# Backward pass of a test-time-trained GELU layer: the normal distribution function as g over z, multiplied by GpSimd, and g turned one step ahead

## The chip, the cores and the metric

The kernel runs on one core of a Trainium2 chip. The metric is the device time of one execution in microseconds; the time before is 13243.92 us, the median of three runs (13230.94 to 13251.06). The engines are called PE (the matrix engine), ACT (the scalar engine, which evaluates the activation functions), DVE (the vector engine), POOL (GpSimd) and SP (which issues the transfers).

## The reference, cut to what matters

The model has two layers. Layer 0 (convolutions, windowed attention, a gated unit, twice) is not touched. Layer 1 takes the image x (2 x 64 channels x 256 x 256 pixels), adapts a small two-layer network to it by two steps of gradient descent, and applies it:

```python
def _modifier(params, x):
    w1, gn_w, gn_b, w2 = params
    h = jnp.einsum('bchw,oc->bohw', x, w1)          # 128 hidden channels
    ...                                             # group norm: h -> z = h * scale + bias
    h = _gelu(h)                                    # exact GELU: g = z * Phi(z)
    return jnp.einsum('bohw,co->bchw', h, w2)
loss_fn = lambda ps: _surprise(_modifier(ps, feat) + feat, running_mean, running_var)
for _ in range(INNER_STEPS - 1):                    # 3 - 1 = 2 steps
    grads = jax.grad(loss_fn)(params)
    moms = ...; params = ...
```

The backward pass needs the derivative of the exact GELU, Phi(z) + z * phi(z), with Phi the distribution function and phi the density of the normal distribution. It then needs two sums over all pixels for the weights' gradients: x with dh (the gradient at the hidden layer) and y with g, where y here is the gradient at the output.

## The kernel before, in words

The function `backward` runs once in each of the two steps of descent. An image is cut into strips of 8 row pairs and a strip into 4 units of 2; with two images a strip makes 8 units, and 16 strips make 128 units for each pass, 256 for both. A unit is a tile of 128 hidden channels by 2 x 512 pixels. Each engine has a written-out order of one "step" for each unit, and semaphores between the engines are all that sets the time. Step u works on several units at once: its front half on unit u, its back half on unit v = u - 3; tiles with four buffers (`g`, `z`, `zz`, `den`, `gz`) hold the units between.

The order within a step before the change:

- PE: `pd` (line 2416: the product of w2 with y of unit v), `g` of unit v turned into the two halves of the PSUM tile `pt` (line 2402, the helper `turn`; all turns have that line and go by their source tile), `ph` (line 2235: the hidden product of unit u, in one buffer), y turned into half 0, x turned into half 1, `dh` turned into both halves, `py` (line 2449: the output product of unit u), and last the 32 small products of lines 2460 and 2461 into `ps_e`. Every turn into a half of `pt` waits until the copy of the half's last content is done.
- ACT: copies of turned g (line 2470), Gelu from `ph` to `g` (line 2485), copies of turned y and x (line 2475), z from `ph` by Identity, copy of the second half of turned dh, z squared from `ph` to `zz`, `den` = zz + 1e-30 (line 2508). In every second step, the odd one, two Exp (line 2513) turn two units of `zz` into the density; ACT then loads another function table before them and loads the old one before the next Gelu.
- POOL: for unit u - 2, z = density * z (line 2526) and `gz` = gz + z (line 2530); for unit u, `xb` (line 2538) and `gz` = g * z (line 2542).
- DVE: dh of unit v (line 2561), y of unit u - 1 (line 2570), the reciprocal of `den` of unit u - 1 in two halves (lines 2581 and 2588) with the copy of the first half of turned dh between them (line 2585), and then line 2591:

```python
nc.vector.scalar_tensor_tensor(gz[:, r, :, :], gz[:, r, :, :], TINY / 2, den[:, r, :, :],
                               ALU.add, ALU.mult)
```

So Phi is (g * z + 0.5e-30) / (z * z + 1e-30): the product on POOL, the reciprocal and the second product on DVE. Steps with an even index follow one with Exp; "E" below is such a step and "O" the odd one.

Of the kernel before, what the change touches and what calls it, by code (L numbers as in the profile page):

```python
# [31 lines left out]
TINY = 1e-30  # L32
# [11 lines left out]
def constants():  # L44
# [21 lines left out]
        "tiny": np.full((P, 1), TINY),  # L66
# [1688 lines left out]
def layer1(nc, I, sem, sbt, pst, clear, c, IMG, STAT, out):  # L1755
# [32 lines left out]
        h_done gelu_ready z_ready zz_ready den_ready gz_ready density_ready tail_ready inverse_ready phi_ready  # L1788
# [545 lines left out]
def backward(nc, sbt, pst, clear, c, S, allsems, x_in, prm, w1t, w2n, sc, bi, ab, dhs, acct):  # L2334
# [7 lines left out]
    names = """h_done gelu_ready z_ready zz_ready den_ready gz_ready density_ready tail_ready inverse_ready phi_ready  # L2342
# [23 lines left out]
    with ExitStack() as ctx:  # L2366
# [11 lines left out]
        gt = sbt(ctx, "gt", [P, 2, 4, HID])  # L2378
# [7 lines left out]
        with nc.Block() as block:  # L2386
# [12 lines left out]
            def _(pe):  # L2399
# [5 lines left out]
                def step(s, i, real):  # L2405
# [5 lines left out]
                    if back:  # L2411
                        pe.wait_ge(S["y_ready"], v + DONE)
                        pe.wait_ge(S["dh_ready"], v - 1 + DONE)
                        for par in range(2):
                            hp = slice(64 * par, 64 * par + 64)
                            mm = nc.tensor.matmul(pd[:, par, :], w2n[hp, :], ys[hp, r, :], start=True, stop=True)
                        mm.then_inc(S["d_done"], 1)
                        pe.wait_ge(S["copied_d0"], v - 1 + DONE)
                        turn(g[:, r, 0, :], 0, "turned_g0")
                        pe.wait_ge(S["copied_d1"], v - 1 + DONE)  # L2420
                        if not real(LAG + 1):
                            pe.wait_ge(S["copied_x"], u - 1 + DONE)
                        turn(g[:, r, 1, :], 1, "turned_g1")
                    if front:
                        pe.wait_ge(S["zz_ready"], u - 1 + DONE)
                        hidden_on_pe(nc, pe, S, u, s, n, k, w1t, xs, ph)
# [18 lines left out]
                    if front:  # L2445
# [5 lines left out]
                        mm.then_inc(S["y_done"], 1)  # L2451
                    if back:
# [4 lines left out]
                        for b in range(4):  # L2457
                            for par in range(2):
                                ends = dict(start=(kv + par + b == 0), stop=(kv == UNITS - 1 and par == 1 and b == 3))
                                nc.tensor.matmul(pe_[0:64, :], xt[:, r, b, par, :], dt[:, par, b, :], **ends)  # L2460
                                mm = nc.tensor.matmul(pe_[64:128, :], yt[:, b, par, :], gt[:, par, b, :], **ends)  # L2461
# [5 lines left out]
            def _(act):  # L2467
# [10 lines left out]
                def step(s, i, real):  # L2478
# [5 lines left out]
                    def affine(dst, func, name):  # L2484
                        nc.scalar.activation(dst[:, i % RING, :, :], ph[:, :, :], func, bias=bi[:, n:n + 1],  # L2485
                                             scale=sc[:, n:n + 1]).then_inc(S[name], 1)

                    if back:
                        act.wait_ge(S["ef_done"], v - 1 + DONE)
                        copy_hidden(v, gt[:, 0, :, :], 0, "g0")  # L2490
                        copy_hidden(v, gt[:, 1, :, :], 1, "g1")
                    if front:
                        act.wait_ge(S["h_done"], u + DONE)
                        act.wait_ge(S["turned_g1"], u - RING + DONE)
                        act.wait_ge(S["dgelu_ready"], u - RING + DONE)
                        affine(g, ACT.Gelu, "gelu_ready")
                    if back:
                        copy_channels(v, yt[:, :, :, :], 0, "y")
                    if front:
                        act.wait_ge(S["ef_done"], u - RING + DONE)  # L2500
                        copy_channels(u, xt[:, i % RING, :, :, :], 1, "x")
                        affine(z, ACT.Identity, "z_ready")
                    if back:
                        copy_hidden(v, dt[:, 1, :, :], 1, "d1")
                    if front:
                        affine(zz, ACT.Square, "zz_ready")
                        act.wait_ge(S["zz_ready"], u + DONE)
                        nc.scalar.activation(den[:, i % RING, :, :], zz[:, i % RING, :, :], ACT.Identity, bias=c("tiny")  # L2508
                                             ).then_inc(S["den_ready"], 1)
                        if i % 2 == 1:  # L2510
                            act.wait_ge(S["den_ready"], u + DONE)
                            for j in ((i - 1) % RING, i % RING):
                                nc.scalar.activation(zz[:, j, :, :], zz[:, j, :, :], ACT.Exp, bias=c("log_peak"),  # L2513
                                                     scale=-0.5).then_inc(S["density_ready"], 1)
# [4 lines left out]
            def _(pool):  # L2519
                def step(s, i, real):  # L2520
                    u = s * BODY + i
                    if real(2):
                        w, r = u - 2, (i - 2) % RING
                        pool.wait_ge(S["density_ready"], w + DONE)
                        pool.wait_ge(S["gz_ready"], w + DONE)
# [6 lines left out]
                    if real(0):  # L2532
                        n, k = place(i)
                        if k == 0:
# [5 lines left out]
                        pool.wait_ge(S["z_ready"], u + DONE)  # L2540
                        pool.wait_ge(S["dh_ready"], u - RING + DONE)
                        nc.gpsimd.tensor_tensor(gz[:, i % RING, :, :], g[:, i % RING, :, :], z[:, i % RING, :, :], ALU.mult  # L2542
                                                ).then_inc(S["gz_ready"], 1)
# [4 lines left out]
            def _(dve):  # L2548
                def step(s, i, real):
# [37 lines left out]
                    if real(1):  # L2587
                        nc.vector.reciprocal(den[:, r, 1, :], den[:, r, 1, :]).then_inc(S["inverse_ready"], 1)  # L2588
                        dve.wait_ge(S["inverse_ready"], w + DONE)
                        dve.wait_ge(S["gz_ready"], w + DONE)  # L2590
                        nc.vector.scalar_tensor_tensor(gz[:, r, :, :], gz[:, r, :, :], TINY / 2, den[:, r, :, :],  # L2591
                                                       ALU.add, ALU.mult).then_inc(S["phi_ready"], 1)
# [30 lines left out]
```

## Time and profile before

| | |
|---|---|
| median of three runs | 13243.92 us |
| the profiled execution's own time | 13238.77 us |
| its span, first to last instruction | 13236.9 us |
| busy share of the span | PE 88%, DVE 59%, ACT 47%, POOL 26% |
| mean granted clock of PE | 0.955 of full |
| the two backward passes, about | 9639 to 11079 us, 11463 to 12889 us |

The shares are means over a dozen stages. A row of windows gives the stretch, its length, the busy time of PE, PEld (weight loads), DVE, ACT and POOL, the granted clock of PE, and the DMA engines' share and GB/s. The change is in the backward passes alone, about 22% of the span, so the profile is to be read there. A row of a timeline gives the start in us, the length in us, the engine, line and operation, the written and read tiles, and in brackets how long the engine sat idle before and what ended it. Rows merged into one ("x4") give the length of all of them. A group of "lines" gives the busy time in us, the mean length in ns, and after the second bar the idle time in front of it. PE's products are pipelined and overlap, so their cost here is the distance from start to start.

### The profile page before, as it was taken

The page shows a single profiled execution, that of the slowest core. Times are in us where ns is not written, and L with a number is a line of the kernel's source. Part 1 is how long each engine was busy: PE and PEld are TensorE (multiplying, and loading weights), DVE is VectorE, ACT ScalarE, POOL GpSimd, SP SyncE. Part 2 cuts the span into 40 slices and gives each one's busy share as a digit, 9 for nine tenths or more (in the row PEclk, how much of TensorE's full clock was granted, in tenths as well). Part 3 has the DMA queues.
Part 4 walks back from the last instruction along what each step waited for, and adds up shares of the span by engine and source line. Part 5 has one row for each costly group of instructions (what it writes and reads, how often), then busy time and mean ns, then how long its engine had stood idle before and what let it go on. Part 6 is the DMA issues. An engine that isn't in the chain of part 4 may idle for free. (4 is left out here: it accounts for less than half of the span.)

```text
span 13236.9 us, 172983 instructions
## 1 busy us (share of the span) xinstructions
PE 11684.4 (88%) x61006; PEld 5768.3 (44%) x61006; DVE 7745.5 (59%) x8677; ACT 6213.2 (47%) x8062; POOL 3398.7 (26%) x2078
## 2 busy tenths in 40 slices
PE   7989999899899799899998998998878887788878
PEld 4544444345433255444443363336245553255542
DVE  3445555324555444455552265552589996699992
ACT  2435555204422144355550062222578885688875
POOL 2320000000123233100000002220067773277760
PEclk9999999999999899999999999999989998999999
DMA  4543232697633255423228894333200001200006
GB/s 123 170 150 80 77 86 72 154 226 265 227 106 110 80 159 167 123 76 87 75 72 206 199 328 147 113 106 136 103 27 25 22 25 52 72 22 25 22 16 203
DMA packets 999941, 1499.88 MB, mean 113 GB/s; under 512 B 93424, under 2 KB 887088, under 8 KB 897200
## 3 DMA queue, kind: packets, MB, share of 16 engines
q1 hardware_dynamic: 931504, 1428.12, 36.1%
q10 hardware_dynamic: 68096, 67.12, 1.6%
q8 instruction: 225, 3.69, 0.1%
q14 instruction: 116, 0.95, 0.0%
HBM read 839.98 MB, written 655.10 MB: 113 GB/s over the span
## 5 line engine op out<-in xcount | busy, mean ns | idle before, releaser
L1210 DVE TENSOR_REDUCE a_mx<-ps_p 128x16 f32<-128x1024 f32 x1024 | 1255.3, 1226 | 1240.8 <-PE ps_p L1091 1240.5
L1173 ACT ACTIVATE a_pr<-ps_k 128x1024 f32<-128x1024 f32 x1024 | 992.3, 1021 | 827.7 <-PE ps_k L1111 793.4
L1091 PE MATMUL ps_p<-a_kb,a_q 64*128 64x256 f32 x8192 | 1168.0, 403 | 210.4 <-DVE a_mx L1210 208.2
L1091 PEld LDWEIGHTS ps_p<-a_kb,a_q 64*128 64x128 f32 x8192 | 727.4, 187 | 1088.5 <-DVE a_mx L1210 714.8
L1368 PE MATMUL ps_l<-l_v,l_band 128*128 128x512 f32 x2560 | 1109.7, 595 | 99.1 <-DMA l_v<-V 96.5
L532 POOL TENSOR_TENSOR g_xd<-g_xs 128x1280 f32<-128x1280 f32 x64 | 149.5, 2336 | 3441.7 <-DMA g_x<-X 3441.7
L1683 ACT ACTIVATE g_ge<-g_xc,dwb 128x1024 f32<-128x1024 f32 x256 | 280.0, 1140 | 1548.3 <-DVE g_xc L1702 1548.3
L2581 DVE RECIPROCAL den<-den 128x512 f32<-128x512 f32 x256 | 855.1, 3340 | 2.2 <-ACT den L2508 2.2
L2588 DVE RECIPROCAL den<-den 128x512 f32<-128x512 f32 x256 | 853.9, 3336 | 0.0
L1521 ACT ACTIVATE x_sq<-ps_c 128x512 f32<-128x512 f32 x256 | 152.9, 597 | 1465.2 <-PE ps_c L1486 1465.2
L1368 PEld LDWEIGHTS ps_l<-l_v,l_band 128*128 128x128 f32 x2560 | 485.1, 190 | 723.9 <-issue 704.5
L2235 PE MATMUL ps_h<-xs,w1t 64*128 64x512 f32 x2560 | 724.5, 649 | 76.1 <-DMA xs<-IMG 71.6
L2526 POOL TENSOR_TENSOR z<-zz,z 128x1024 f32<-128x1024 f32 x256 | 639.4, 2498 | 360.2 <-ACT zz L2513 360.2
L2402 PE MATMUL ps_t<-cst,dh 128*128 128x128 f32 x2048 | 344.0, 320 | 389.3 <-ACT yt L2475 389.3
L2460 PEld LDWEIGHTS ps_e<-dt,xt 128*64 128x64 f32 x4096 | 541.4, 157 | 320.1 <-issue 161.9
L2542 POOL TENSOR_TENSOR gz<-g,z 128x1024 f32<-128x1024 f32 x256 | 604.2, 2360 | 282.8 <-ACT z L2485 282.8
L2460 PE MATMUL ps_e<-dt,xt 128*64 128x128 f32 x4096 | 577.9, 302 | 91.1 <-DVE dt L2585 88.0
L2530 POOL TENSOR_TENSOR gz<-gz,z 128x1024 f32<-128x1024 f32 x256 | 603.1, 2356 | 168.9 <-DVE gz L2591 158.7
L1399 DVE TENSOR_TENSOR l_a<-ps_l,l_a 128x512 f32<-128x512 f32 x256 | 176.9, 691 | 750.5 <-PE ps_l L1368 750.2
L1111 PE MATMUL ps_k<-a_qm,a_kb 32*128 32x512 f32 x4096 | 583.9, 640 | 6.1 <-ACT a_pr L1173 6.1
L2308 ACT ACTIVATE g<-ps_h,bi,sc 128x1024 f32<-128x1024 f32 x384 | 457.0, 1203 | 277.8 <-PE ps_h L2235 277.2
L2461 PE MATMUL ps_e<-gt,yt 128*64 128x128 f32 x4096 | 577.9, 302 | 0.0
(364 smaller groups left out, 24162.7 us busy)
## 6 DMA issues: line engine op xcount, KB each, us to landing
xs<-IMG SPq DMA_DIRECT2D x192, 1024.0 KB, 4.7
AO<-a_ao SPq DMA_DIRECT2D x128, 1024.0 KB, 7.5
g_xs<-XH SPq DMA_DIRECT2D x64, 1280.0 KB, 6.0
X<-p_x SPq DMA_DIRECT2D x64, 1024.0 KB
XH<-p_xh SPq DMA_DIRECT2D x64, 1024.0 KB, 3.9
V<-p_v SPq DMA_DIRECT2D x64, 1024.0 KB, 3.9
a_xs<-XH SPq DMA_DIRECT2D x64, 1024.0 KB, 9.9
l_v<-V SPq DMA_DIRECT2D x256, 256.0 KB, 11.3
```

Of the source, the lines that this page charges most:

```text
L1091: mm = nc.tensor.matmul(pp[:, k, t, :], q[rows_of, i % 4, px], kb[rows_of, i % 4, :, :].rearrange("p h k -> p (h k)"), start=True, stop=True)
L1111: mm = nc.tensor.matmul(pk[:, j % 2, j // 2, :], kb[rows_of, i % 4, 2 * (j % 2):2 * (j % 2) + 2, :].rearrange("p h k -> p (h k)"), qm[rows ...
L1173: nc.scalar.activation(pr[:, h, pair, :, :], pk[:, pair, :, :], ACT.Exp).then_inc(S["probs_ready"], 1)
L1210: nc.vector.reduce_max(mx[:, i % 2, 2 * g:2 * g + 2, :, 8].rearrange("p t (k h) -> p k t h", k=2), pp[:, :, :, :].rearrange("p k t (h c) - ...
L1368: mm = nc.tensor.matmul(out, matrix(x), source(x), start=(x == 0), stop=(x == 4))
L2235: mm = nc.tensor.matmul(ph[:, par, :], w1t[hp, :], xs[hp, n, UNIT * k:UNIT * k + UNIT, :], start=True, stop=True)
L2460: nc.tensor.matmul(pe_[0:64, :], xt[:, r, b, par, :], dt[:, par, b, :], **ends)
L2526: nc.gpsimd.tensor_tensor(z[:, r, :, :], zz[:, r, :, :], z[:, r, :, :], ALU.mult).then_inc(S["tail_ready"], 1)
L2530: nc.gpsimd.tensor_tensor(gz[:, r, :, :], gz[:, r, :, :], z[:, r, :, :], ALU.add).then_inc(S["dgelu_ready"], 1)
L2542: nc.gpsimd.tensor_tensor(gz[:, i % RING, :, :], g[:, i % RING, :, :], z[:, i % RING, :, :], ALU.mult).then_inc(S["gz_ready"], 1)
L2581: nc.vector.reciprocal(den[:, r, 0, :], den[:, r, 0, :])
L2588: nc.vector.reciprocal(den[:, r, 1, :], den[:, r, 1, :]).then_inc(S["inverse_ready"], 1)
```

## The change

Phi becomes g * (1 / (z + 1e-12)), where g itself is taken as Gelu(z + 1e-12). ACT first writes z from `ph` and then, waiting for it, takes Gelu of z from SBUF with the lift as bias; `den` is z plus the lift and `zz` the square of z, both read from SBUF too. PE's `ph` is therefore read by one activation and waits for z of the unit before in place of zz. DVE keeps the two halves of the reciprocal and loses line 2591. POOL multiplies g by the reciprocal for unit u - 2, at the head of its step, in place of g * z for unit u at its end. The turn of g leaves its place between `pd` and `ph`: PE now turns g of unit v + 1 after `py`, ahead of the 32 small products of unit v; ACT copies it after zz at the end of its step, ahead of the Exp, into one of two buffers of `gt`.

```diff
-TINY = 1e-30
+LIFT = 1e-12
...
         dh = sbt(ctx, "dh", [P, 2, 2, COLS])
         xt = sbt(ctx, "xt", [P, RING, 4, 2, 64])
         yt = sbt(ctx, "yt", [P, 4, 2, 64])
-        gt = sbt(ctx, "gt", [P, 2, 4, HID])
+        gt = sbt(ctx, "gt", [P, 2, 2, 4, HID])
         dt = sbt(ctx, "dt", [P, 2, 4, HID])
         ph = pst(ctx, "ps_h", [P, 2, COLS])
         pd = pst(ctx, "ps_d", [P, 2, COLS])
@@ -2415,14 +2415,8 @@
                             hp = slice(64 * par, 64 * par + 64)
                             mm = nc.tensor.matmul(pd[:, par, :], w2n[hp, :], ys[hp, r, :], start=True, stop=True)
                         mm.then_inc(S["d_done"], 1)
-                        pe.wait_ge(S["copied_d0"], v - 1 + DONE)
-                        turn(g[:, r, 0, :], 0, "turned_g0")
-                        pe.wait_ge(S["copied_d1"], v - 1 + DONE)
-                        if not real(LAG + 1):
-                            pe.wait_ge(S["copied_x"], u - 1 + DONE)
-                        turn(g[:, r, 1, :], 1, "turned_g1")
                     if front:
-                        pe.wait_ge(S["zz_ready"], u - 1 + DONE)
+                        pe.wait_ge(S["z_ready"], u - 1 + DONE)
                         hidden_on_pe(nc, pe, S, u, s, n, k, w1t, xs, ph)
                     if back:
                         pe.wait_ge(S["copied_g0"], v + DONE)
@@ -2449,6 +2443,17 @@
                             mm = nc.tensor.matmul(py[64 * par:64 * par + 64, :], prm[:, 64:128], g[:, i % RING, par, :],
                                                   start=True, stop=True)
                         mm.then_inc(S["y_done"], 1)
+                    if real(LAG - 1):
+                        rg = (i - LAG + 1) % RING
+                        if back:
+                            pe.wait_ge(S["copied_d0"], v + DONE)
+                        pe.wait_ge(S["gelu_ready"], v + 1 + DONE)
+                        turn(g[:, rg, 0, :], 0, "turned_g0")
+                        if back:
+                            pe.wait_ge(S["copied_d1"], v + DONE)
+                        else:
+                            pe.wait_ge(S["copied_x"], u + DONE)
+                        turn(g[:, rg, 1, :], 1, "turned_g1")
                     if back:
                         pe.wait_ge(S["copied_d0"], v + DONE)
                         pe.wait_ge(S["copied_d1"], v + DONE)
@@ -2458,7 +2463,7 @@
                             for par in range(2):
                                 ends = dict(start=(kv + par + b == 0), stop=(kv == UNITS - 1 and par == 1 and b == 3))
                                 nc.tensor.matmul(pe_[0:64, :], xt[:, r, b, par, :], dt[:, par, b, :], **ends)
-                                mm = nc.tensor.matmul(pe_[64:128, :], yt[:, b, par, :], gt[:, par, b, :], **ends)
+                                mm = nc.tensor.matmul(pe_[64:128, :], yt[:, b, par, :], gt[:, kv % 2, par, b, :], **ends)
                         mm.then_inc(S["ef_done"], 1)
                 steps(pe, step)
@@ -2481,37 +2486,36 @@
                     n, k = place(i)
                     front, back = real(0), real(LAG)
-                    def affine(dst, func, name):
-                        nc.scalar.activation(dst[:, i % RING, :, :], ph[:, :, :], func, bias=bi[:, n:n + 1],
-                                             scale=sc[:, n:n + 1]).then_inc(S[name], 1)
-
+                    if front:
+                        act.wait_ge(S["h_done"], u + DONE)
+                        act.wait_ge(S["dgelu_ready"], u - RING + DONE)
+                        nc.scalar.activation(z[:, i % RING, :, :], ph[:, :, :], ACT.Identity, bias=bi[:, n:n + 1],
+                                             scale=sc[:, n:n + 1]).then_inc(S["z_ready"], 1)
+                        act.wait_ge(S["z_ready"], u + DONE)
+                        act.wait_ge(S["turned_g1"], u - RING + DONE)
+                        nc.scalar.activation(g[:, i % RING, :, :], z[:, i % RING, :, :], ACT.Gelu, bias=c("lift")
+                                             ).then_inc(S["gelu_ready"], 1)
                     if back:
                         act.wait_ge(S["ef_done"], v - 1 + DONE)
-                        copy_hidden(v, gt[:, 0, :, :], 0, "g0")
-                        copy_hidden(v, gt[:, 1, :, :], 1, "g1")
-                    if front:
-                        act.wait_ge(S["h_done"], u + DONE)
-                        act.wait_ge(S["turned_g1"], u - RING + DONE)
-                        act.wait_ge(S["dgelu_ready"], u - RING + DONE)
-                        affine(g, ACT.Gelu, "gelu_ready")
-                    if back:
                         copy_channels(v, yt[:, :, :, :], 0, "y")
                     if front:
                         act.wait_ge(S["ef_done"], u - RING + DONE)
                         copy_channels(u, xt[:, i % RING, :, :, :], 1, "x")
-                        affine(z, ACT.Identity, "z_ready")
+                        nc.scalar.activation(den[:, i % RING, :, :], z[:, i % RING, :, :], ACT.Identity, bias=c("lift")
+                                             ).then_inc(S["den_ready"], 1)
                     if back:
                         copy_hidden(v, dt[:, 1, :, :], 1, "d1")
                     if front:
-                        affine(zz, ACT.Square, "zz_ready")
+                        nc.scalar.activation(zz[:, i % RING, :, :], z[:, i % RING, :, :], ACT.Square
+                                             ).then_inc(S["zz_ready"], 1)
+                    if real(LAG - 1):
+                        copy_hidden(v + 1, gt[:, (i - LAG + 1) % 2, 0, :, :], 0, "g0")
+                        copy_hidden(v + 1, gt[:, (i - LAG + 1) % 2, 1, :, :], 1, "g1")
+                    if front and i % 2 == 1:
                         act.wait_ge(S["zz_ready"], u + DONE)
-                        nc.scalar.activation(den[:, i % RING, :, :], zz[:, i % RING, :, :], ACT.Identity, bias=c("tiny")
-                                             ).then_inc(S["den_ready"], 1)
-                        if i % 2 == 1:
-                            act.wait_ge(S["den_ready"], u + DONE)
-                            for j in ((i - 1) % RING, i % RING):
-                                nc.scalar.activation(zz[:, j, :, :], zz[:, j, :, :], ACT.Exp, bias=c("log_peak"),
-                                                     scale=-0.5).then_inc(S["density_ready"], 1)
+                        for j in ((i - 1) % RING, i % RING):
+                            nc.scalar.activation(zz[:, j, :, :], zz[:, j, :, :], ACT.Exp, bias=c("log_peak"),
+                                                 scale=-0.5).then_inc(S["density_ready"], 1)
                 steps(act, step)
@@ -2521,8 +2525,13 @@
                     u = s * BODY + i
                     if real(2):
                         w, r = u - 2, (i - 2) % RING
+                        pool.wait_ge(S["inverse_ready"], w + DONE)
+                        pool.wait_ge(S["gelu_ready"], w + DONE)
+                        pool.wait_ge(S["dh_ready"], w - RING + DONE)
+                        pool.sem_inc(S["xb_free"], 1)
+                        nc.gpsimd.tensor_tensor(gz[:, r, :, :], g[:, r, :, :], den[:, r, :, :], ALU.mult
+                                                ).then_inc(S["phi_ready"], 1)
                         pool.wait_ge(S["density_ready"], w + DONE)
-                        pool.wait_ge(S["gz_ready"], w + DONE)
                         nc.gpsimd.tensor_tensor(z[:, r, :, :], zz[:, r, :, :], z[:, r, :, :], ALU.mult
                                                 ).then_inc(S["tail_ready"], 1)
                         pool.wait_ge(S["tail_ready"], w + DONE)
@@ -2537,10 +2546,6 @@
                         pool.sem_inc(S["xb_free"], 1)
                         nc.gpsimd.tensor_scalar(as_rows(xb[:, i % 2, :]), rows(xs, n, k), ab[:, 1:2], ab[:, 0:1],
                                                 ALU.mult, ALU.add).then_inc(S["xb_ready"], 1)
-                        pool.wait_ge(S["z_ready"], u + DONE)
-                        pool.wait_ge(S["dh_ready"], u - RING + DONE)
-                        nc.gpsimd.tensor_tensor(gz[:, i % RING, :, :], g[:, i % RING, :, :], z[:, i % RING, :, :], ALU.mult
-                                                ).then_inc(S["gz_ready"], 1)
                 steps(pool, step)
@@ -2586,10 +2591,6 @@
                                               ).then_inc(S["copied_d0"], 1)
                     if real(1):
                         nc.vector.reciprocal(den[:, r, 1, :], den[:, r, 1, :]).then_inc(S["inverse_ready"], 1)
-                        dve.wait_ge(S["inverse_ready"], w + DONE)
-                        dve.wait_ge(S["gz_ready"], w + DONE)
-                        nc.vector.scalar_tensor_tensor(gz[:, r, :, :], gz[:, r, :, :], TINY / 2, den[:, r, :, :],
-                                                       ALU.add, ALU.mult).then_inc(S["phi_ready"], 1)
                 steps(dve, step)
 _INS = ["x"] + [f"L0_conv_{k}" for k in "pos_w pos_b ln1_g ln1_b qkv_w qkv_b lepe_w lepe_b wo_w wo_b ln2_g ln2_b fc1_w fc1_b pw_w dw_w dw_b fc2_w fc2_b".split()] + [
```

## Rows read from the trace of the kernel before

**Rows 1.** Busy time of the engines over the first backward pass; clock at full is 1.00.

```profile
9639.00:11079.00 1440.00, 1159.96 (x8706) 728.79 (x8706) 1388.62 (x941) 1205.69 (x1407) 1017.01 (x512) 0.92 0.06 22
```

**Rows 2.** Groups of instructions, same pass: count, busy us and mean ns, idle before.

```profile
L2581 DVE RECIPROCAL den<-den 128x512 f32<-128x512 f32 x126 | 420.9, 3340 | 0.0
...
L2591 DVE SCALAR_TENSOR_TENSOR gz<-gz,den 128x1024 f32<-128x1024 f32 x127 | 233.9, 1841 | 4.4
...
L2561 DVE SCALAR_TENSOR_TENSOR dh<-ps_d,gz 128x1024 f32<-128x1024 f32 x128 | 155.4, 1214 | 3.9 <-PE ps_d L2416 3.9
...
L2570 DVE SCALAR_TENSOR_TENSOR ys<-ps_y,ab,xb 128x512 f32<-128x512 f32 x126 | 93.7, 744 | 0.0
...
L2585 DVE COPY dt<-ps_t 128x512 f32<-128x512 f32 x128 | 84.0, 656 | 31.9 <-PE ps_t L2402 30.7
...
L2542 POOL TENSOR_TENSOR gz<-g,z 128x1024 f32<-128x1024 f32 x126 | 297.4, 2360 | 133.9 <-ACT z L2485 133.9
```

**Rows 3.** Line 2591 in that pass: least, median, longest ns; first and last start.

```profile
L2591 DVE SCALAR_TENSOR_TENSOR gz<-gz,den x127: 1224/1228/2703, 9661.2 to 11058.0; 128x1024 f32<-128x1024 f32 x127
```

**Rows 4.** Order of time on PE, three steps: start, us, tile, idle before.

```profile
10410.23 1.97 PE L2402 MATMUL ps_t<-cst,dh 128*128 128x128 f32 x8 [2.34 <-ACT yt L2475]
...
10415.50 1.13 PE L2416 MATMUL ps_d<-ys,w2n 64*128 64x512 f32 x4
...
10416.56 1.09 PE L2402 MATMUL ps_t<-cst,g 128*128 128x128 f32 x8
...
10417.58 1.13 PE L2235 MATMUL ps_h<-xs,w1t 64*128 64x512 f32 x4
...
10420.49 1.14 PE L2402 MATMUL ps_t<-cst,dh 128*128 128x128 f32 x8 [0.76 <-ACT yt L2475]
...
10421.56 1.08 PE L2449 MATMUL ps_y<-g,prm 128*64 128x512 f32 x4
...
10423.55 0.32 PE L2460 MATMUL ps_e<-dt,xt 128*64 128x128 f32 x1 [0.91 <-DVE dt L2585]
...
10425.44 1.13 PE L2416 MATMUL ps_d<-ys,w2n 64*128 64x512 f32 x4
...
10432.30 1.14 PE L2402 MATMUL ps_t<-cst,dh 128*128 128x128 f32 x8 [2.34 <-ACT yt L2475]
...
10433.37 1.51 PE L2449 MATMUL ps_y<-g,prm 128*64 128x512 f32 x4
...
10437.80 1.13 PE L2416 MATMUL ps_d<-ys,w2n 64*128 64x512 f32 x4
```

**Rows 5.** Order of time on ACT, turn from one step to the next.

```profile
10422.37 1.24 ACT L2485 ACTIVATE zz<-ps_h,bi,sc 128x1024 f32<-128x1024 f32 x1
10423.64 1.15 ACT L2508 ACTIVATE den<-zz,cst 128x1024 f32<-128x1024 f32 x1
10424.81 1.28 ACT L2513 ACT_TABLE_LOAD   x1
10426.10 2.19 ACT L2513 ACTIVATE zz<-zz,cst 128x1024 f32<-128x1024 f32 x2
10428.20 1.05 ACT L2470 COPY gt<-ps_t 128x512 f32<-128x512 f32 x2
10429.27 1.28 ACT L2485 ACT_TABLE_LOAD   x1
10430.57 1.20 ACT L2485 ACTIVATE g<-ps_h,bi,sc 128x1024 f32<-128x1024 f32 x1
10431.67 0.58 ACT L2475 COPY yt<-ps_t 128x512 f32<-128x512 f32 x1
```

**Rows 6.** Windows on PE's clock in these steps; the columns of rows 1.

```profile
10410.20:10412.20 2.00, 1.97 (x10) 1.64 (x12) 1.11 (x3) 1.57 (x2) 0.98 (x2) 0.50 0.00 0
...
10434.90:10437.80 2.90, 2.90 (x32) 2.73 (x30) 2.87 (x2) 1.67 (x2) 2.90 (x2) 0.59 0.00 0
10437.80:10441.00 3.20, 3.20 (x19) 1.52 (x18) 3.20 (x4) 1.07 (x2) 1.97 (x2) 1.00 0.00 0
```

More of the change, by code:

```diff
@@ L65, in constants @@
         "eps": np.full((P, 1), LN_EPS),
-        "tiny": np.full((P, 1), TINY),
+        "lift": np.full((P, 1), LIFT),
         "log_peak": np.full((P, 1), np.log(INV_SQRT_2PI)),
@@ L1787, in layer1 @@
     S = {k: sem("m_" + k) for k in """in_loaded0 in_loaded1 out_stored0 out_stored1 turned copied gram_done summed
-        h_done gelu_ready z_ready zz_ready den_ready gz_ready density_ready tail_ready inverse_ready phi_ready
+        h_done gelu_ready z_ready zz_ready den_ready density_ready tail_ready inverse_ready phi_ready
         xb_free xb_ready dgelu_ready y_done y_ready stats_ready d_done dh_ready ef_done out_ready
@@ L2334, in backward @@
 def backward(nc, sbt, pst, clear, c, S, allsems, x_in, prm, w1t, w2n, sc, bi, ab, dhs, acct):
-    names = """h_done gelu_ready z_ready zz_ready den_ready gz_ready density_ready tail_ready inverse_ready phi_ready
+    names = """h_done gelu_ready z_ready zz_ready den_ready density_ready tail_ready inverse_ready phi_ready
         dgelu_ready y_done xb_ready y_ready d_done dh_ready ef_done summed
```

## The prediction

> **What bounds the kernel now.** The page puts PE first, but its share is a mean over stages, so I begin with the windows of a backward pass [rows 1]. There DVE is busy 1388.62 of 1440 us, PE 1159.96, ACT 1205.69, POOL 1017.01: DVE looks like the bound. The groups by line say what it is busy with [rows 2]: two reciprocals of 3.34 us a step, and line 2591 with 1.84 us. The reader should notice that the mean of 1841 ns hides a spread from 1224 to 2703 [rows 3]. The starts of that line also give the pace: 127 of them from 9661.2 to 11058.0, so 11.09 us a step or 22.17 us for a pair of an even and an odd step; a pair is the true period, since Exp runs in odd steps alone.
>
> The question is then how far behind DVE the next limit lies, and only the order of time on PE can tell [rows 4]. PE works in a ring: pd, g, ph, then it waits for ACT to evaluate Gelu and copy y, then dh, py, the 32 products, and pd again. Step O runs from 10415.50 to 10425.44, 9.94 us, with .91 us of idling for DVE's copy before the products; step E from there to 10437.80, 12.36 us. So the ring without its wait for DVE takes 9.03 + 12.36 = 21.4 us a pair, only 0.8 us under the pace. DVE and this ring are nearly tied. That decides the rest: a microsecond taken from DVE is worth little, and one put into the ring costs in full.
>
> E is longer for two reasons. ACT comes late, with two Exp and two table loads in front of Gelu [rows 5]. And PE, after 2.34 us without work, runs slowly: in one E the 8 turns of dh take 1.97 us instead of 1.14, in the next py takes 1.51 instead of 1.08 [rows 4], while the windows show the clock at 0.50 and 0.59 of full, its lower level of 1.2 GHz for all or most of the stretch, and at 1.00 afterwards [rows 6]. From dh to pd the two E take 5.27 and 5.50 us; the same work costs (10421.56 - 10420.49) + 1.06 + (10425.44 - 10423.55) = 4.02 at the full clock, where 1.06 is the pitch of a product of pd's form (10415.50 to 10416.56). A slow stretch is worth 1.25 to 1.48 us; I take 1.4.
>
> **The change part by part.** *DVE.* Line 2591 goes: 233.9 us in 127 steps. What remains is 1388.62 - 233.9 = 1155 us over 128 steps, 9.0 us a step or 18.0 a pair, well under the ring. Read as a saving it would be 256 x 1.841 = 471 us; whether any of it arrives depends on the ring.
>
> The Trainium skill (GPSIMD Engine Reference, Specifications) says that GpSimd shares its SBUF interfaces with VectorE, which collide when a VectorE instruction has two SBUF inputs. The spread of line 2591 agrees [rows 3]; by that page alone the undisturbed 1.22 us would be the instruction's own and the rest would be the collision's, both of them gone afterwards.
>
> *POOL.* One multiplication replaces another of the same size, 2.36 us [rows 2]; the sum stays at 1017.01 / 128 = 7.9 us a step. Its order changes: after the reciprocal it now runs three operations, about 3 x 2.36 = 7.1 us, until dh may start. A whole step of over 9 us lies between the end of that reciprocal and the dh that needs it, so some 2 us of cover remain. If that cover were gone, dh, turned dh and the products would be late next.
>
> *ACT, work.* The number of activations and copies stays. Gelu, den and zz read SBUF; den, which does so now, takes 1.15 us against 1.20 to 1.24 of those from PSUM [rows 5]. That is a gain of about 0.05 us each, off the path for den and zz. I assume the same two table loads a pair: one before Exp, one before Gelu.
>
> *ACT, order.* This is the costly part. Gelu used to follow ph at once. Now z comes first and Gelu waits for it. The nearest row is zz followed by den, which waits in the same way: 1.27 us from start to start (10422.37 to 10423.64) [rows 5]. It lies wholly between ph and Gelu, PE having nothing else to do. Below it the bound is 1.05, the pitch of two Exp (2.10 / 2), above it 1.3, with a table load between.
>
> *PE.* The turn of g (1.02 us, 10416.56 to 10417.58) moves from behind pd to behind py. It stays in the ring, so it neither gains nor costs by itself; but it moves behind the copy of dh on DVE. With pd at 0, dh on DVE ends at 1.13 + 1.21 = 2.3, y and the first reciprocal half end at about 6.4, the copy at 7.1 [rows 2]; py ends at about 7.3 (below). So that wait, .91 us before, is covered in O, with 0.2 us to spare, and in E by more; late by 0.3 us it would lengthen O by as little. The earlier turn also takes ACT's two g copies (1.05 us) out of the time ahead of Gelu in E.
>
> **The sum, without slow stretches.** O, from pd at 0: ph starts at 1.06 and is done at 2.19; z 2.24 (0.05 is what yt's copy to dh's turn took: 10431.67 + .58 to 10432.30); Gelu 3.51; y's copy 4.56 (pitch 1.05); dh on PE 5.19 (.63 later, as in rows 5 and 4); py 6.26; g 7.32; products 8.34; next pd 10.23. On ACT meanwhile: x's copy 5.03, den 5.50, the dh copy 6.55, zz 7.02 (a short copy counted at 0.47, an estimate from .58 less the overlap of 0.1 that successive activations show), g's copies 8.07, table load 9.14, Exp 10.43, end 12.53, that is 2.30 in E.
>
> E: ph is done at 2.19, z starts at 2.30, the table load at 3.54, Gelu 4.84 (1.30 after the load, as 10429.27 to 10430.57), y's copy 5.89, dh on PE 6.52, py 7.59, g 8.65, products 9.67, pd 11.56. Together 21.79 us.
>
> Then the clock. PE idles in E from about 3.2 to 6.52, 3.3 us, more than the 2.34 that was followed by a slow stretch in every E. I charge 1.4. In O it idles from 3.2 to 5.19, 2.0 us; before, 2.34 brought a slow stretch and .76 and .91 did not [rows 4]. Nearer to 2.34, but shorter: I charge half, 0.7. In the new ring turns, py, g and products stand in a row without a wait, so a slow stretch costs its whole length wherever it falls. A pair takes 21.79 + 1.4 + 0.7 = 23.89 us, against 22.17: 1.72 more. Of the 64 pairs of a pass about 63 are steady, 126 in all: 217 us. From the profiled execution's 13238.8 us that gives 13456; it lies 5 us under the median of the runs, so 13461.
>
> The Trainium skill (TensorE: Matmul & The Clock Gate, Part 1) says that the lower clock is the default state and that activity releases it; idling brings it back. This speaks against a change that adds idling to PE, and the trace agrees: 0.50 and 0.59 after 2.34 us of idling. By that rule, read as if both idles of the new pair fell under it, the sum would be the case "both slow" below.
>
> **Rivals.** *DVE is the bound after all:* the ring follows DVE, and the pair falls by what line 2591 took, at least 2 x 1.23 and at most 2 x 1.84: 13239 - 471 = 12768, or with the lower price 12925. For it speaks DVE's 96% [rows 1]; against it the ring, 21.4 us a pair before anything is added. It would need Gelu's result early enough to take 2 us out of both steps. Chance 0.08.
> *Faster, a little:* PE keeps the full clock in both steps. The pair is 21.79, 0.38 less, times 126: 48 us, 13196. It decides at 0.38 us of slow clock a pair, against 1.4 now. Chance 0.15.
> *No change within 0.2%* (26 us, about what a measurement of this kernel can tell from none): the slow stretch of E falls mostly into the idling, 0.2 to 0.6 us a pair. Chance 0.11.
> *Both slow:* O falls to the low clock each time: 21.79 + 2.8 = 24.59, 2.42 more, 305 us, 13549. Chance 0.21.
> *The forecast,* E slow and O sometimes, from 23.2 (O never, 13374) to 24.2: 0.45.
>
> **Range and chances.** Below 13190 lies little more than the first rival, above 13570 a both-slow case with every other term at its upper end, so 13190 to 13570; the likeliest case's own range is 13350 to 13500. Faster 0.23, same 0.11, slower 0.66.
>
> **What would show it.** In the profile after: DVE without line 2591 and busy well under 96% in the pass, with idle time before dh or its copy; POOL's multiplication free of stretched instances; on PE one idle of about 3.3 us in E and 2.0 in O before the turn of dh, put down to ACT's copy of y; Gelu 1.27 us after z in O and about 2.5 in E; no wait before the 32 products. The prediction is wrong if z and Gelu start before PE has gone idle, if a slow stretch does not follow the idles, or if the pace is set by a wait of DVE on POOL's chain.

## The result and the profile after

The changed kernel takes 13391.53 us (median of 4 runs, 13384.59 to 13402.2) against 13246.52 us before (4 runs): a ratio of 1.0108, 95% interval 1.0096 to 1.012. It is slower by 145 us; the forecast was 13461, inside its range, and some 70 us too high.

The windows of the first backward pass and of one slow stretch of PE answer to [rows 1, 6]; the columns are the same.

```profile
9639.00:11154.00 1515.00, 1155.29 (x8712) 719.89 (x8712) 1164.94 (x813) 1178.90 (x1407) 997.10 (x512) 0.91 0.06 22
...
10424.60:10429.10 4.50, 4.49 (x22) 2.63 (x22) 3.83 (x3) 3.50 (x5) 1.93 (x2) 0.67 0.00 0
```

The pass has grown by 75 us, though every engine does the same or less: DVE 1164.94 us where it had 1388.62, ACT 1178.90 where it had 1205.69. Nothing in the pass is near full any more. So the groups of DVE, which answer to [rows 2], and the waits (engine, tile and line, who was waited for, us in total, times, the longest):

```profile
L2586 DVE RECIPROCAL den<-den 128x512 f32<-128x512 f32 x128 | 427.9, 3343 | 0.0
...
L2566 DVE SCALAR_TENSOR_TENSOR dh<-ps_d,gz 128x1024 f32<-128x1024 f32 x128 | 156.7, 1224 | 291.1 <-PE ps_d L2416 291.1
...
L2590 DVE COPY dt<-ps_t 128x512 f32<-128x512 f32 x128 | 84.4, 660 | 43.7 <-PE ps_t L2402 43.7
```

```profile
POOL gz L2532 <- DVE den L2593: 477.2, 126, 4.9
...
PE ps_t L2402 <- ACT yt L2480: 335.1, 126, 3.4
...
DVE dh L2566 <- PE ps_d L2416: 286.9, 127, 4.6
```

Line 2591 is gone, and its time came back as idling: DVE waits 291.1 us for PE's pd in front of dh, and POOL waits 477.2 us for the reciprocal. Nobody waits for POOL. What everyone waits for in the end is PE, and PE waits 335.1 us for ACT's copy of y before it may turn dh. The order of time on PE (answering to [rows 4]) shows where:

```profile
10408.02 1.13 PE L2416 MATMUL ps_d<-ys,w2n 64*128 64x512 f32 x4
...
10408.98 1.02 PE L2235 MATMUL ps_h<-xs,w1t 64*128 64x512 f32 x4
...
10412.96 1.15 PE L2402 MATMUL ps_t<-cst,dh 128*128 128x128 f32 x8 [1.94 <-ACT yt L2480]
...
10414.04 1.08 PE L2443 MATMUL ps_y<-g,prm 128*64 128x512 f32 x4
...
10415.26 1.09 PE L2402 MATMUL ps_t<-cst,g 128*128 128x128 f32 x8
...
10418.18 1.13 PE L2416 MATMUL ps_d<-ys,w2n 64*128 64x512 f32 x4
...
10424.61 1.14 PE L2402 MATMUL ps_t<-cst,dh 128*128 128x128 f32 x8 [3.42 <-ACT yt L2480]
...
10425.68 1.57 PE L2443 MATMUL ps_y<-g,prm 128*64 128x512 f32 x4
...
10427.18 1.97 PE L2402 MATMUL ps_t<-cst,g 128*128 128x128 f32 x8
...
10431.18 1.13 PE L2416 MATMUL ps_d<-ys,w2n 64*128 64x512 f32 x4
...
10436.13 1.78 PE L2402 MATMUL ps_t<-cst,dh 128*128 128x128 f32 x8 [1.94 <-ACT yt L2480]
...
10442.67 1.13 PE L2416 MATMUL ps_d<-ys,w2n 64*128 64x512 f32 x4
```

The idle before the turn of dh is 1.94 us in O and 3.42 in E (2.0 and 3.3 forecast). It is the only wait of PE that these rows name, but g's turn in O stands 0.14 us after the end of py. It waits for DVE's copy of dh, which ends at 10415.20:

```profile
10414.58 0.62 DVE L2590 COPY dt<-ps_t 128x512 f32<-128x512 f32 x1
```

In each of the 40 odd steps at the full clock (of 58 counted) g's turn starts 0.05 to 0.06 us after that copy ends. So at the full clock DVE's copy holds the odd step as tightly as ACT does.

Where a slow stretch follows the idle, py and g's turn take 1.57 and 1.97 us instead of 1.08 and 1.09, and the clock's mean is 0.67 (window above). Step O runs from 10408.02 to 10418.18, E to 10431.18, the next O, slow, to 10442.67. Last, the order of time on ACT, for [rows 5]:

```profile
10410.05 1.21 ACT L2492 ACTIVATE z<-ps_h,bi,sc 128x1024 f32<-128x1024 f32 x1 [3.21 <-PE ps_h L2235]
...
10411.29 1.15 ACT L2496 ACTIVATE g<-z,cst 128x1024 f32<-128x1024 f32 x1
...
10412.34 0.57 ACT L2480 COPY yt<-ps_t 128x512 f32<-128x512 f32 x1
...
10415.95 1.07 ACT L2475 COPY gt<-ps_t 128x512 f32<-128x512 f32 x2
...
10417.04 1.28 ACT L2517 ACT_TABLE_LOAD   x1
...
10418.34 2.19 ACT L2517 ACTIVATE zz<-zz,cst 128x1024 f32<-128x1024 f32 x2
...
10420.43 1.18 ACT L2492 ACTIVATE z<-ps_h,bi,sc 128x1024 f32<-128x1024 f32 x1
...
10421.64 1.28 ACT L2496 ACT_TABLE_LOAD   x1
...
10422.93 1.15 ACT L2496 ACTIVATE g<-z,cst 128x1024 f32<-128x1024 f32 x1
...
10423.99 0.57 ACT L2480 COPY yt<-ps_t 128x512 f32<-128x512 f32 x1
```

Gelu starts 1.24 us after z in O (10410.05 to 10411.29), and in E 2.50 us after it, with the table load between. From z of O to z of E, 10.38 us, ACT does not rest; z of E is late by what the Exp still take.

Over the pass the 128 starts of pd, from 9665.07 to 11140.05, give 23.23 us a pair, against 22.14 for those before (9660.23 to 11065.99). All figures "a pair" below are taken in this way; the last steps of a pass are shorter, so the mean O and the mean E add up to a little more. Without the ends of the pass, 10 of 59 even steps took 11.4 us, 48 about 13.0 and one 13.9; of 58 odd ones 40 took 9.97 to 10.17 and 18 about 11.5. So E costs 11.43 us, or 1.6 more with the low clock, and O 10.10, or 1.4 more. Before the change all 59 even steps had the low clock, and no odd one.

### The profile page after: what moved, and what is told of

Same layout as the page of the kernel before. It is cut to its first block and busy times, and to the rows that moved or that the text cites. A ratio compares the mean times of both kernels' runs of the same rounds, so it can differ in the third digit from the quotient of the medians.

```text
span 13382.8 us, 173030 instructions
## 1 busy us (share of the span) xinstructions
PE 11679.3 (87%) x61006; PEld 5752.0 (43%) x61006; DVE 7298.4 (55%) x8421; ACT 6159.8 (46%) x8062; POOL 3359.4 (25%) x2078
## 5 line engine op out<-in xcount | busy, mean ns | idle before, releaser
L2532 POOL TENSOR_TENSOR gz<-g,den 128x1024 f32<-128x1024 f32 x256 | 604.4, 2361 | 977.9 <-DVE den L2593 977.9
L2566 DVE SCALAR_TENSOR_TENSOR dh<-ps_d,gz 128x1024 f32<-128x1024 f32 x256 | 313.5, 1224 | 581.1 <-PE ps_d L2416 581.1
L2539 POOL TENSOR_TENSOR gz<-gz,z 128x1024 f32<-128x1024 f32 x256 | 602.9, 2355 | 20.1
L2535 POOL TENSOR_TENSOR z<-zz,z 128x1024 f32<-128x1024 f32 x256 | 603.8, 2359 | 2.0
L2402 PEld LDWEIGHTS ps_t<-cst,dh 128*128 128x128 f32 x2048 | 242.7, 152 | 748.4 <-ACT yt L2480 734.0
L1126 PE MATMUL ps_a<-a_pr,a_vp 128*32 128x512 f32 x4096 | 545.5, 605 | 2.9 <-ACT a_pr L1173 2.2
## 6 DMA issues: line engine op xcount, KB each, us to landing
l_v<-V SPq DMA_DIRECT2D x256, 256.0 KB, 11.4
```

What stands on the lines that cost most here:

```text
L2402: mm = nc.tensor.transpose(pt[:, slot, P * b:P * b + P], src[:, P * b:P * b + P], c("ident"))
L2532: nc.gpsimd.tensor_tensor(gz[:, r, :, :], g[:, r, :, :], den[:, r, :, :], ALU.mult).then_inc(S["phi_ready"], 1)
L2535: nc.gpsimd.tensor_tensor(z[:, r, :, :], zz[:, r, :, :], z[:, r, :, :], ALU.mult).then_inc(S["tail_ready"], 1)
L2539: nc.gpsimd.tensor_tensor(gz[:, r, :, :], gz[:, r, :, :], z[:, r, :, :], ALU.add).then_inc(S["dgelu_ready"], 1)
```

## The experiments

The theory: PE and ACT form one ring in the backward pass, which sets the time; z in front of Gelu lengthens it, and so does the low clock that follows PE's idling. The rivals: the new place of the multiplication (POOL behind the reciprocal), the early turn of g, DVE. The cuts of code are shortened to what matters.

**Gelu first.** Gelu reads ph again, z follows; the lift in Gelu's argument is left out.

```diff
-  z = Identity(ph);  wait z_ready(u);  g = Gelu(z, bias=lift)
-  copy y;  copy x;  den = z + lift;  copy d1;  zz = Square(z)
+  g = Gelu(ph, bias=bi, scale=sc)
+  copy y;  copy x;  z = Identity(ph);  copy d1;  wait z_ready(u);  den = z + lift;  zz = Square(z)
```

> The changed kernel with Gelu taken from ph at once and z after it (the lift in Gelu's argument is left out). Ring theory: Gelu no longer waits 1.24 us for z, so PE idles about 0.8 us in O (no slow stretch there) and about 3.3 us in E; a pair falls from 23.2 to about 21.9 us, some 165 us less than the changed kernel, near the kernel before (within 50 us of it). Rival, POOL's multiplication behind the reciprocal sets the pace: no change from 13390 us, since DVE and POOL keep their order.

Measured 13034.95 us, ratio to the kernel before 0.984 [0.9823, 0.9856]: 357 us less than the changed kernel, twice what was expected. All of the loss and more hangs on the place of z, by itself and by the low clock that comes with it (the run with filled idle parts the two). PE first, then ACT's Gelu of an O, an E and the next O:

```profile
10406.70 1.15 PE L2402 MATMUL ps_t<-cst,dh 128*128 128x128 f32 x8 [2.39 <-ACT yt L2480]
...
10418.76 1.09 PE L2402 MATMUL ps_t<-cst,g 128*128 128x128 f32 x8 [1.13 <-DVE dt L2590]
...
10427.08 1.14 PE L2402 MATMUL ps_t<-cst,dh 128*128 128x128 f32 x8 [2.39 <-ACT yt L2480]
```

```profile
10413.75 1.20 ACT L2493 ACTIVATE g<-ps_h,bi,sc 128x1024 f32<-128x1024 f32 x1 [2.06 <-PE ps_h L2235]
...
10425.34 1.21 ACT L2493 ACTIVATE g<-ps_h,bi,sc 128x1024 f32<-128x1024 f32 x1
...
10434.11 1.20 ACT L2493 ACTIVATE g<-ps_h,bi,sc 128x1024 f32<-128x1024 f32 x1 [2.06 <-PE ps_h L2235]
```

From Gelu of O to Gelu of E ACT works without a rest, 11.59 us in the pair shown (up to 11.80 in others), and 8.77 us bring Gelu of the next O; together 20.4, which is the pass's 20.43 a pair. Two things differed from the forecast of 21.9. No even step had the low clock (all 59 took 10.4 us), although PE idles 2.39 us in each. And in O a new wait appears, 1.13 us for DVE's copy of dh before g's turn, now that Gelu comes early: the wait that the forecast for the changed kernel had left 0.2 us of cover. It takes back what O could have gained, so O is 10.07 us in the mean, no shorter than in the changed kernel at the full clock.

**Turn back.** The changed kernel with g's turn and copies between pd and ph.

```diff
-  PE: py; turn g(v + 1); products        ACT: ... zz; copy g0, g1 (v + 1); Exp
+  PE: pd; turn g(v); ph; ...; products   ACT: copy g0, g1 (v); z; Gelu; ... zz; Exp
```

> The changed kernel with g's turn and its copies put back between pd and ph. Ring theory: the same 1.02 us stands in the ring at either place and the copies hide behind ph, so the time stays within 40 us of 13390. Rival, the early turn (behind DVE's copy of dh) is what costs: 100 us or more of the loss comes back.

Measured 13359.22 us, ratio 1.0084 [1.0067, 1.01]: 32 us less than the changed kernel. The place of the turn is not the loss; by itself it costs about 30 us here. That is the clock: 11 of 58 odd steps and 44 of 59 even ones have the low clock, where 18 and 49 had.

**Filled idle.** Turns of a constant in PE's idle before the turn of dh.

```diff
+  if front and back:
+      pe.wait_ge(S["y_ready"], u - 1 + DONE)
+      for b in range(13 if i % 2 else 24):
+          nc.tensor.transpose(py[:, 0:P], c("ident"), c("ident"))
   turn(dh ...)
```

> The changed kernel with useless turns of a constant on PE in its idle before the turn of dh: 13 in odd steps (1.6 us), 24 in even steps (3.0 us), written to ps_y before it is used. Ring theory with the clock: PE keeps its full clock, a pair takes 21.5 to 21.8 us as in the steps that ran at full clock (11.43 and 10.0 to 10.2), 180 to 215 us less than the changed kernel, 13175 to 13210 us. Rival, the slow clock lies in waits anyway: no change, or a few us more.

Measured 13167.49 us, ratio 0.9939 [0.9922, 0.9956]: 224 us less. The window of the pass shows the clock at 1.00:

```profile
9700.00:11000.00 1300.00, 1242.17 (x10464) 866.22 (x10462) 1096.73 (x754) 1099.94 (x1330) 944.19 (x484) 1.00 0.07 23
```

O now takes 10.07 us in the mean and E 11.44 (11.43 to 11.45), each time: 21.47 us a pair. This is the ring of the changed kernel at the full clock, and shows what the low clock costs there, 1.76 us a pair. It also parts the 357 us of the run before: 224 are the low clock, and the other 132 are the place of z alone, between two runs at the full clock (21.47 and 20.43 a pair). Those come from E, 11.44 against 10.40 us; O takes 10.07 us in both. The useless work makes the changed kernel faster than the one before.

**Before without line 2591.** Its work is left out; DVE goes straight from the reciprocal to dh.

```diff
-  nc.vector.scalar_tensor_tensor(gz, gz, TINY / 2, den, ALU.add, ALU.mult).then_inc(S["phi_ready"], 1)
+  # the second reciprocal itself raises phi_ready; POOL: gz = g - z in place of g * z
```

> The kernel before without line 2591 on DVE (phi is then wrong: the product with the reciprocal is left out, and POOL subtracts z from g in place of multiplying). Ring theory: DVE is freed of 1.84 us a step, but the ring of 21.4 us a pair is left, 50 to 100 us less than 13245. Rival, DVE was the bound: 300 to 470 us less.

Measured 13250.34 us, ratio 1.0 [0.999, 1.0009]: no gain at all. ACT's Gelu of an O, an E and an O, then DVE's copy of dh in that E:

```profile
10410.29 1.21 ACT L2485 ACTIVATE g<-ps_h,bi,sc 128x1024 f32<-128x1024 f32 x1 [0.38 <-PE ps_h L2235]
...
10422.10 1.20 ACT L2485 ACTIVATE g<-ps_h,bi,sc 128x1024 f32<-128x1024 f32 x1
...
10432.35 1.21 ACT L2485 ACTIVATE g<-ps_h,bi,sc 128x1024 f32<-128x1024 f32 x1 [0.43 <-PE ps_h L2235]
```

```profile
10425.07 0.69 DVE L2585 COPY dt<-ps_t 128x512 f32<-128x512 f32 x1 [2.27 <-PE ps_t L2402]
```

O fell from some 9.7 to 9.14 us, as its wait for DVE went; but Gelu of E still comes 11.81 us after that of O, ACT being busy all the while, and 10.25 us, with a low clock in each E, lead back to Gelu of O: 22.06. What O gained E gave back (12.82 to 13.26 us). DVE's saving turned into waiting for PE, 2.27 us in the row.

**Before, filled.** Is it then the clock that holds the kernel before?

```diff
+  for b in range(0 if i % 2 else 15): transpose(py[:, 0:P], ident, ident)   # before turn(dh)
```

> The kernel before with 15 useless turns of a constant (1.9 us) in PE's idle of 2.34 us in even steps. Clock: the slow stretch that followed it in every even step goes, 1.25 to 1.48 us a pair, 155 to 185 us less than the kernel before, about 13075 us. Rival, DVE's 98% is a bound of its own right behind the ring: less than 60 us gained.

Measured 13252.2 us, ratio 1.0002 [0.9993, 1.0012]: nothing either. In the step shown the useless turns had to wait for DVE's y, and end later than dh was to start; line 2591 meanwhile stretches to 3.05 us:

```profile
10410.23 3.46 PE L2439 MATMUL ps_y<-cst 128*128 128x128 f32 x15 [2.02 <-DVE ys L2574]
```

```profile
10405.31 3.05 DVE L2595 SCALAR_TENSOR_TENSOR gz<-gz,den 128x1024 f32<-128x1024 f32 x1
```

DVE is 98.7% busy in that run (1184.35 us of 9700 to 10900; before it was 97.6%, 1171.22 us): it is a bound of its own, as the rival said. The edit is not a clean one: the fill itself delays dh, 14 of 59 even steps keep the low clock, and line 2591 takes 2.01 us in the mean where it took 1.85. So both together:

```diff
-  nc.vector.scalar_tensor_tensor(gz, ...)      # line 2591, as above
+  for b in range(0 if i % 2 else 15): transpose(py[:, 0:P], ident, ident)
```

> Both edits on the kernel before: without line 2591 on DVE (phi wrong as in the run without it: no product with the reciprocal, POOL subtracts z from g) and with 15 useless turns in PE's idle of even steps. Two tied bounds: neither edit alone gained anything, together the pair falls to ACT's unbroken 11.81 us from Gelu of an odd step to Gelu of the next even one and 8.77 us back by PE at full clock, 20.6 us, about 13050 us. Rival, something else (POOL's chain) holds 22.1 us: within 40 us of 13248.

Measured 13083.13 us, ratio 0.9873 [0.9857, 0.989]: 168 us less, 20.82 us a pair, at the full clock:

```profile
9700.00:10900.00 1200.00, 1050.89 (x8683) 679.55 (x8681) 1043.34 (x720) 1082.32 (x1267) 899.76 (x460) 1.00 0.07 25
```

Neither edit alone moves the time, the two together do. Before the change the ring of PE and ACT, low clock included, takes 22.1 us a pair, and DVE stands so close behind it, with some 0.5 us a pair of idle, that the clock alone gave nothing.

**Phi alone.** Gelu first and the turn back, both edits above together, leave the new form of Phi.

```diff
-  z; wait; Gelu(z, lift)          PE: py; turn g(v + 1); products
+  Gelu(ph); ...; z; wait; den     PE: pd; turn g(v); ph
```

> Both parts undone, only Phi's new form left: Gelu from ph first, g turned and copied between pd and ph again (the lift in Gelu's argument is left out). Clock theory: with g's copies in between, PE has two idles again and the slow stretch of 1.25 to 1.5 us comes back in even steps, so about 13200 us, 160 to 190 us above the run with Gelu first. Rival, the early turn is worth nothing by itself (the run with the turn put back showed 30 us): 13035 us within 40.

Measured 13106.22 us, ratio 0.9894 [0.9877, 0.991]. So g over z by POOL is worth 140 us by itself. Freeing DVE alone gave nothing, as the run without line 2591 showed; here den no longer waits for zz on ACT as well (11.51 us from Gelu of O to Gelu of E, where it was 11.81, 0.3 us a pair), and the low clock comes in 18 of 59 even steps instead of all, some 0.9 us a pair (an estimate from the mean E with it and at the full clock: 13.05 and 11.73 us without line 2591, 11.87 and 11.43 here). The early turn then gives another 71 us, less than the expected 160 to 190, since the low clock does not come every time. PE's idle is the same 2.3 us as before the change, and this one is followed by the full clock:

```profile
10415.20 1.14 PE L2402 MATMUL ps_t<-cst,dh 128*128 128x128 f32 x8 [2.33 <-ACT yt L2475]
```

**Phi on DVE.** In the changed kernel DVE makes the product after its reciprocal.

```diff
-  pool: gz = g * den        # ahead of the density's product
+  dve:  gz = g * den        # after the second reciprocal half
```

> The changed kernel with the product of g and the reciprocal made by DVE after its second reciprocal half, as line 2591 was, in place of POOL. Ring theory: DVE has 1.0 to 3.2 us idle before dh in every step and the product takes 1.2 to 2.7 us there, so the time stays within 40 us of 13390. Rival, which engine makes the product matters: 100 us or more in either direction.

Measured 13396.62 us, ratio 1.011 [1.0093, 1.0127]: as the changed kernel. Which engine multiplies does not matter there.

**Products late.** The ring holds 1.89 us of products that nobody awaits; they could fill PE's idle of the next step.

```diff
   PE: pd; ph; turn y; turn x
+      products of v - 1          # xt in 8 buffers, yt in 2; DVE's sum after its second reciprocal
       turn dh; py; turn g
-      products of v
```

> The changed kernel with the 32 products of a unit moved behind the turn of x in the next step, into PE's idle (8 buffers of turned x, 2 of turned y). Ring theory: 1.89 us leave the ring in each step and the idles shrink below 1.5 us; a pair falls from 23.2 to about 19.7 us, some 440 us less than the changed kernel, near 12950 us, short of the 18.1 us of DVE's work. Rival, ACT or POOL holds the pace: less than 100 us gained.

> Gelu from ph first (lift in its argument left out) and the 32 products in the next step's idle. Ring theory: ACT's unbroken chain from Gelu of an odd step to Gelu of the next even one, 11.59 us, and from there 7.1 us by PE, 18.7 us a pair, little over DVE's 18.1: 12800 to 12860 us. Rival, DVE's copy of dh closes a ring of its own with PE: 10 us a step, no more than 13000 us.

Measured 13130.19 us, ratio 0.9914 [0.9898, 0.9931], and with Gelu first 13076.14, ratio 0.9871 [0.9854, 0.9887]: 261 us less than the changed kernel where 440 were expected, and with Gelu first 41 us more than without the move, where 12800 to 12860 us were expected. O did shorten, to 8.1 us; but E stayed at 12.5 to 14.0: PE now idles in one piece after the products, and all 59 even steps have the low clock in both runs. With Gelu first, ACT also waits 0.7 us in O for the turn of dh, so that Gelu of O to Gelu of E takes 12.35 us, not 11.59. From the second of the two:

```profile
10431.22 1.76 PE L2402 MATMUL ps_t<-cst,dh 128*128 128x128 f32 x8 [3.13 <-ACT yt L2481]
```

The last run fills that idle with 20 turns in even steps (Gelu first, the lift in its argument left out):

```diff
   products of v - 1
+  for b in range(0 if i % 2 else 20): transpose(py[:, 0:P], ident, ident)
   turn dh
```

> Gelu from ph first, the 32 products in the next step's idle, and 20 useless turns of a constant (2.5 us) in the 3.13 us that PE still idles in even steps. Ring and clock: the slow stretch of even steps goes, a pair falls from 20.8 to 19.2 to 19.5 us, 12870 to 12910 us. Rival, the even step is held by ACT's chain and not by PE's clock: within 40 us of 13076.

Measured 12873.04 us, ratio 0.972 [0.9704, 0.9737], 19.13 us a pair (O 8.19, E 11.03), as expected. It is the fastest version, 372 us under the kernel before and 518 under the changed one; its window, with the clock at 1.00 and DVE busy 93%, PE 95% and ACT 95% of it:

```profile
9700.00:10800.00 1100.00, 1047.17 (x8916) 714.98 (x8916) 1021.02 (x716) 1046.45 (x1261) 895.71 (x459) 1.00 0.08 28
```

## Why the prediction was right, and where it was off

- *That the time is set by the ring and not by DVE*: right for the changed kernel as a whole. DVE waits for pd in every step, POOL's place is without effect, and z's place carries the loss. In O at the full clock, though, the ring runs through DVE's copy of dh as well.
- *z ahead of Gelu, 1.27 us*: 1.24 measured in O; 2.50 in E with the load between, 2.54 forecast. The run with Gelu first shows that this, and not the turn, makes the kernel slower. But it did not cost its whole length: at the full clock 1.04 us a pair, all of it in E, and the rest of the loss came by the clock.
- *The sum without slow stretches*, 21.79: 21.47 measured by the filled run, O 10.07 for 10.23 and E 11.44 for 11.56. This sum was 0.32 too long, made up of small terms: ph follows pd after 0.96 us where 1.06 was charged.
- *The clock*, 2.1 us a pair: 0.31 too much. With the 0.32 of the sum above it makes the forecast 0.63 us a pair, some 80 us, too long, about half each; the pass's later start, below, takes 10 of them back, which leaves the 70. E was charged 1.4 each time; it fell to the low clock in 49 of 59, a mean of 12.76 - 11.44 = 1.32. O was charged 0.7, half of a stretch; it fell in 18 of 58, a mean of 10.54 - 10.07 = 0.47. Together 1.79, which with 21.47 gives 23.26, near the 23.23 of the pass. That is 1.09 more than before a pair, times 126, 137 us; the first pd of the pass starts 5 us later (9665.07 for 9660.23), which for two passes adds 10. The Trainium skill (TensorE: Matmul & The Clock Gate, Part 1) has idling bring the low clock; the runs agree in the direction, but 1.94 us brought it in 18 of 58 and 3.42 us in 49 of 59, so the case "both slow" did not come about. The forecast reasoned from the length of the idle, and the length does not decide (last section): that half a stretch for O came near 0.47 is luck in part. Its own sign of being wrong, an idle that no slow stretch follows, showed in 10 even steps and 40 odd ones.
- *The turn of g neither gains nor costs*: about right, 32 us.
- *The cover of DVE's copy*, 0.2 us in O: there is none. At the full clock g's turn starts as soon as the copy ends and waits up to 0.15 us for it; with Gelu first the wait grew to 1.13 us and more.
- *The ring before, 21.4 us a pair, 0.8 under the pace*: this step was wrong, though the forecast did not hang on it. The 0.9 us that O waited for DVE could not be taken off the pair, since ACT is busy without a break for 11.81 us from Gelu of O to Gelu of E, before the change (the row below, to 10430.57 in [rows 5]) as without line 2591. The run without line 2591 shows the ring at the full 22.1; expected were 50 to 100 us, measured none.

```profile
10418.76 1.21 ACT L2485 ACTIVATE g<-ps_h,bi,sc 128x1024 f32<-128x1024 f32 x1 [0.38 <-PE ps_h L2235]
```

- *The rival that DVE is the bound after all*, 12768 us: false, DVE's work of a pass fell by 224 us and its waits for pd alone grew to 291. What was said of the collision held: with line 2591 gone, POOL's three products take 2355 to 2361 ns in the mean, where that of the density took 2499 before (line 2526). In the pass before, the 63 instances of line 2591 that began while a product of POOL ran took 2.23 to 2.70 us; of the 64 that began ahead of the density's product all but one took 1.22 to 1.23 us, and that product took 2.64 us in the mean. The Trainium skill (GPSIMD Engine Reference, Specifications) has GpSimd share its SBUF interfaces with VectorE, contended by a VectorE instruction with two SBUF inputs. These figures agree.

## What to carry to other kernels

When the busiest engine is full, look for a second ring of waits of the same length before buying time on the first: here neither bound gave anything when it was lifted alone, and both together 168 us. An operation put between a product and the activation that PE awaits lengthens the ring, however idle its engine is, as far as no other wait covers it: here z took 1.24 us a step and cost 1.04 us a pair directly, and 1.76 by the low clock. Work that nobody waits for, moved into the idle of the engine that closes the ring, shortens the ring; but it did not keep that engine's clock up here, and paid with Gelu first only when useless turns filled the rest of the idle.

## What the runs showed of the hardware that was not expected

The length of one idle of PE does not say whether the low clock follows. After 2.34 us it did in all 59 even steps of the kernel before, and after 2.33 us in 18 of 59 with Phi alone; after 2.39 us with Gelu first it never did; after 1.94 us in 18 of 58, and after 3.42 us in 49 of 59, in the changed kernel. The shape of the work ahead does not settle it either: PE waits for g's copies just ahead both before the change (up to 0.7 us) and with Phi alone (up to 0.8). Odd steps of the changed kernel with the same idle, 1.93 to 1.94 us, fall 18 times and stay up 40 times. What decides stays open. And useless turns in the idle, at 0.13 us each (8 in 1.02 us [rows 4]), were worth 224 us in the changed kernel.
